# Five changes joined in an attention and mixture-of-experts kernel: scan order, row buffers, weight loads, result numbering, final sum

**Profiler page.** The page is one execution under the profiler, slowest core; times in us unless marked ns, Lnnn a source line. Parts: engine busy times, 40 slices in busy tenths (PEclk is TensorE's granted clock), DMA queues, the critical chain, the costliest instruction groups (busy, mean ns, idle before and its releaser), DMA issues.

```text
span 329.4 us, 4309 instructions
## 1 busy us (share of the span) xinstructions
PE 248.2 (75%) x1312; PEld 198.5 (60%) x1312; DVE 172.8 (52%) x500; ACT 109.2 (33%) x254; POOL 154.1 (47%) x205
## 2 busy tenths in 40 slices
PE   6749904947958995375989999999979938980680
PEld 6424803724616664355978888888969828970570
DVE  4359995869784850022556664333423311337495
ACT  3482580149528225011122222234434321230032
POOL 6019299207277777775375444444435421551000
PEclk9987975978795999578899999999999996995597
DMA  6999999950022323436778898898888873268922
GB/s 223 362 341 341 347 386 389 422 215 0 19 99 99 113 100 124 142 134 174 265 263 281 288 314 304 297 356 296 312 298 271 317 176 94 82 202 285 334 77 96
DMA packets 45511, 76.05 MB, mean 231 GB/s; under 512 B 4720, under 2 KB 37040, under 8 KB 45488
## 3 DMA queue, kind: packets, MB, share of 16 engines
q1 hardware_dynamic: 39920, 60.35, 55.4%
q0 software_dynamic: 5568, 15.42, 12.5%
HBM read 44.08 MB, written 31.67 MB: 230 GB/s over the span
## 4 chain that ended last, share of the span: by engine, by line
PE 30%; DMA 23%; DVE 16%; issue 13%; POOL 11%; ACT 4%; SPq 2%; POOLq 0%; ACTq 0%; DVEq 0%
DMA y_rows<-zbuf,early 11%; POOL x_slots L472 9%; DMA early<-x_slots 8%; PE bank L641 5%; PE bank L799 4%; PE bank L810 4%; PE bank L802 4%; PE bank L809 4%; DVE stats L894 3%; PE bank L658 3%; PE bank L649 3%; PE bank L817 2%; PE bank L870 1%; DMA rows<-y_rows 1%; ACT rows L558 1%
## 5 line engine op out<-in xcount | busy, mean ns | idle before, releaser
L494 POOL DMA_INDIRECT y_rows<-zbuf,early x64 | 61.6, 963 | 77.5 <-DVE zbuf L1152 75.7
L1152 DVE COPY zbuf<-bank 128x256 f32<-128x256 f32 x66 | 28.0, 425 | 79.4 <-PE bank L810 70.1
L607 ACT ACTIVATE hT<-bank 128x128 f32<-128x128 f32 x66 | 18.3, 278 | 120.8 <-PE bank L802 120.8
L472 POOL DMA_INDIRECT x_slots<-rows,slot_i x48 | 47.7, 993 | 19.9 <-issue 13.7
L799 PE MATMUL bank<-xT,w_sb 128*128 128x128 f32 x264 | 42.8, 287 | 5.0 <-issue 5.0
L1145 DVE COPY xT<-bank 128x256 f32<-128x256 f32 x66 | 27.5, 417 | 30.3 <-PE bank L817 29.9
L817 PE MATMUL bank<-ident,early 128*128 128x128 f32 x128 | 26.7, 291 | 20.1 <-DMA early<-x_slots 19.7
L802 PE MATMUL bank<-xT,w_sb 128*112 128x128 f32 x264 | 41.3, 281 | 0.0
L809 PE MATMUL bank<-w_sb,hT 128*128 128x256 f32 x132 | 40.9, 392 | 0.0
L810 PE MATMUL bank<-w_sb,hT_r 112*128 112x256 f32 x132 | 40.8, 391 | 0.0
L799 PEld LDWEIGHTS bank<-xT,w_sb 128*128 128x128 f32 x264 | 37.2, 203 | 5.2 <-issue 5.2
(11 more groups left out here) (173 smaller groups left out, 375.5 us busy)
## 6 DMA issues: line engine op xcount, KB each, us to landing
w_sb<-pairs SPq DMA_DIRECT2D x32, 752.0 KB, 6.3
x_slots<-hidT SPq DMA_DIRECT2D x8, 1056.0 KB, 12.7
early<-x_slots SPq DMA_DIRECT2D x64, 132.0 KB, 3.6
y_rows<-zeros SPq DMA_DIRECT2D x6, 1024.0 KB, 10.9
rows<-y_rows SPq DMA_DIRECT2D x3, 1024.0 KB, 6.0
rows<-y_rows SPq DMA_DIRECT2D x8, 384.0 KB, 6.8
x_sb<-x SPq DMA_DIRECT2D x4, 256.0 KB, 3.7
y_rows<-zbuf,early POOLq DMA_INDIRECT x64, 5.0
```

The costliest lines, as they stand in the source:

```text
L472: pool.indirect_dma_start(x_slots, bass.IndirectOffsetOnAxis(ap=slot_i[:, c, k:k + 1], axis=0), xrow[b][:, j, k, :], None).then_inc(sent[k ...
L494: pool.indirect_dma_start(y_rows, bass.IndirectOffsetOnAxis(ap=src.bitcast(U32), axis=0), yS[:, s % 8, :], None).then_inc(scat[s % 8], 16)
L1152: dve.tensor_copy(yS[:, s % 8, :], y_b[s % 2][:, 0:C]).then_inc(y_done, 1)
```

**Timings so far.**

| what | us |
|---|---|
| time, median of 3 runs (lowest to highest) | 331.36 (328.91 to 334.17) |
| the profiled execution: its own time / its span | 331.19 / 329.4 |
| busy: TensorE / its weight loads / VectorE / ScalarE / GpSimd | 248.2 / 198.5 / 172.8 / 109.2 / 154.1 |
| GpSimd's sends to `x_slots`, 48, busy | 47.7 |
| GpSimd's scatters to `y_rows`, 64 (those of ordinary experts), busy | 61.6 |
| expert loop after the last rows were sent: from, to | 153.8, 295.5 |
| from there to the end of the span | 33.9 |
| shares of the chain that ended last | PE 30%, DMA 23%, DVE 16%, issue 13%, POOL 11% |

**Task.**

```python
# x: 2 x 512 tokens, 256 channels
x = x + _layernorm(attn(_layernorm(x)))
x = x + _layernorm(ffn(_layernorm(x)))

def attn(x):                       # per batch of 512 tokens
    ct = concat([shifted(x), x])                       # 512 channels
    re, im = pairs of sigmoid(relu(ct @ W_act.T))
    mag = sqrt(re*re + im*im);  m = cummax(mag, time)
    re_p, im_p = associative_scan(complex product, (re/m, im/m), time)
    r = sigmoid(relu(ct @ W_rec.T))
    return (kv @ W_val.T) * r ** 4

def ffn(x):                        # 64 experts, each token goes to 6
    probs = softmax(x @ gate_w.T);  top 6, weights normed to sum 1
    routed = sum over the 6 of weight * (silu(x @ w1[e].T) @ w2[e].T)   # 176 hidden
    shared = (silu(g) * u) @ shared_down.T                              # 352 hidden
    return routed + shared
```

**Patch.** Five things change together.

- Attention order: batch 0's down sweep comes before batch 1's running maximum; batch 1's down sweep is on VectorE alone; the first half's choice of experts and slots is placed between the block scan and the last three levels of batch 1; on TensorE, ScalarE and GpSimd the logits, row copies and first sends move ahead to match.
- Row buffers: the token number of each row is copied to `token_i` when the row is turned, and the next load into the row buffer waits for that copy instead of the scatter.
- Weights: the row staging buffers `rows0` and `rows1` hold eight more pairs once the sends are out, so the loads are issued at other steps; the extra blocks' weights go into the space of the attention weights, at step 12.
- Numbering: a token's result row is numbered by partition, then block, so that a group is 8 KB of consecutive DRAM per partition.
- Final sum: TensorE takes its first group (k = 2) early, then k = 1 and 0, and adds VectorE's partial sum with an identity matmul for all pairs but the first; ten and five matmuls whose result is not used run before. Statistics and the norm read PSUM there.

```diff
+        attw = sb("attw", [P, 8 * KC * P])
+        wx = attw[:, 0:PW]
+        w_at = [w_sb[:, j, :] for j in range(RING)] + [r[:, PW * j:PW * j + PW] for r in (rows0, rows1) for j in range(4)]
+        token_i = sb("token_i", [P, 16], I32)
...
+        def home(q):
+            return q if q < 2 * RING else q % RING
+        def loaded(q):
+            return 16 * (1 + (q >= 2 * RING) + (q >= 3 * RING))
...
# SP
-            yr = y_rows[0:YTRASH].rearrange("(k c p) d -> p k c d", k=TOPK, c=NT)
+            yr = y_rows[0:YTRASH].rearrange("(k p c) d -> p k c d", k=TOPK, c=NT)
...
+            sp.wait_ge(sent_first, 16 * TOPK * TB)
+            for q in range(RING, RING + 4):
+                load_pair(q)
...
             for s in range(E - 8):
-                if s == E - 2 * RING + 2:
+                if s == 12:
                     load_extra()
-                if s % 2 and s // 2 + RING < E // 2:
+                sp.wait_ge(token_done, s + 1)
+                load_rows(s + 8)
+                if s % 2 and s < RING:
+                    load_pair(s // 2 + RING + 4)
+                if s % 2 and RING <= s < 3 * RING:
+                    sp.wait_ge(y_ps, s + 1 - RING)
+                    load_pair(s // 2 + RING + 4)
+                if s % 2 and 4 * RING <= s < 6 * RING:
                     sp.wait_ge(y_ps, s + 1)
                     load_pair(s // 2 + RING)
-                sp.wait_ge(scat[s % 8], scattered(s))
-                load_rows(s + 8)
...
# POOL
-            pool.wait_ge(blocks_done, 1)
-            for dist in UP[::-1]:
-                level(1, CUT + dist - 1, dist)
-            pool.wait_ge(share_done, 2)
...
-            positions(1)
...
             send(0)
+            pool.wait_ge(kv_done, 2)
+            positions(1)
             pool.wait_ge(pos_done, 4)
             send(1)
...
                 pool.wait_ge(y_done, s + 1)
-                src = xz[:, s - X0, C:C + 1] if is_extra(s) else xg[:, expert(s) % 8, C:C + 1]
-                pool.indirect_dma_start(y_rows, bass.IndirectOffsetOnAxis(ap=src.bitcast(U32), axis=0),
+                pool.wait_ge(token_done, s + 1)
+                pool.indirect_dma_start(y_rows, bass.IndirectOffsetOnAxis(ap=token_i[:, s % 16:s % 16 + 1].bitcast(U32), axis=0),
                                         yS[:, s % 8, :], None).then_inc(scat[s % 8], 16)
...
# ACT
             gate_z(1)
-            first_inv(1)
             gate_r(0)
             gate_r(1)
+            first_inv(1)
...
                 if b == 0:
+                    copy_rows(0)
                     gate_r(2)
                     gate_r(3)
                     gate_silu(0)
-                    copy_rows(0)
...
-                normalise(6 + p, in_work, work, 2 * p, first=0, n=2)
+                normalise(6 + p, in_work, in_sum if p else in_work, 2 * p, first=0, n=2)
...
# PE
-            gate_up(0)
             pe.wait_ge(w_in["gate"], 16)
             pe.wait_ge(y_mul, 2)
             logits(0)
+            gate_up(0, (0,))
+            pe.wait_ge(consts, 15)
+            rank(0)
+            gate_up(0, (1,))
             pe.wait_ge(kv_done, 2)
-            pe.wait_ge(share_done, 3)
             pe.wait_ge(z_th, 4)
             product_v(2)
-            pe.wait_ge(consts, 15)
-            rank(0)
             product_v(3)
...
+            def add_rows(k, c, rows):
+                return pe.matmul(in_sum(c), diag[:, c, k, :], rows, start=(k == 2 and c % 2 == 0),
+                                 stop=(k == 0 and c == 1))
+            pe.wait_ge(h_done, 2 * NB)
+            for _ in range(KEEP):
+                pe.matmul(h_b[0][:], ident[:], x2nT[:, 0, 0:T], start=True, stop=True)
...
+            pe.wait_ge(ya_in[LOW], 16)
+            for _ in range(KEEP // 2):
+                pe.matmul(h_b[0][:], ident[:], x2nT[:, 0, 0:T], start=True, stop=True)
+            pe.wait_ge(ya_in[2], 16)
+            for c in range(NT):
+                add_rows(2, c, ya[2][:, c, :])
             for p in range(4):
-                pe.wait_ge(yb_in[p], 32)
+                pe.wait_ge(yb_in[p], 16)
                 for c in (2 * p, 2 * p + 1):
-                    for k in range(LOW):
-                        mm = pe.matmul(sum_b[p][:, C * (c % 2):C * (c % 2) + C], diag[:, c, k, :], yb[c][:, k, :],
-                                       start=(k == 0), stop=(k == LOW - 1))
+                    for k in (1, 0):
+                        mm = add_rows(k, c, yb[:, k, c, :])
+                if p:
+                    pe.wait_ge(high_done, 1)
+                    pe.matmul(in_sum(2 * p), ident[:], work[:, 2 * p, :], start=False, stop=False)
+                    mm = pe.matmul(in_sum(2 * p + 1), ident[:], work[:, 2 * p + 1, :], start=False, stop=True)
                 mm.then_inc(sum_ps, 1)
...
# DVE
             scan_blocks(0)
+            for dist in UP[::-1]:
+                level(0, 3 * dist - 1, T, dist)
+            dve.tensor_copy(nt0[:, 0:1], nt0[:, 0:1]).then_inc(kv_done, 1)
             dve.wait_ge(z_sq, 4)
             dve.tensor_scalar(Z[:, :, 1, :], Z[:, :, 1, :], 1.0, None, ALU.add).then_inc(z_plus, 1)
             running_max(1)
-            for dist in UP[::-1]:
-                level(0, 3 * dist - 1, T, dist)
-            dve.tensor_copy(nt0[:, 0:1], nt0[:, 0:1]).then_inc(kv_done, 1)
             residual(0)
             columns(0)
             dve.wait_ge(share_done, 2)
             scan_blocks(1)
-            dve.tensor_copy(nt0[:, 0:1], nt0[:, 0:1]).then_inc(blocks_done, 1)
-            for dist in UP[::-1]:
-                level(1, 3 * dist - 1, CUT, dist)
+            choose(0)
+            level(1, 3 * UP[-1] - 1, T, UP[-1])
+            place(0)
+            for dist in UP[-2::-1]:
+                level(1, 3 * dist - 1, T, dist)
             dve.tensor_copy(nt0[:, 0:1], nt0[:, 0:1]).then_inc(kv_done, 1)
-            choose(0)
-            place(0)
...
+                src = xz[:, s - X0, C:C + 1] if is_extra(s) else xg[:, expert(s) % 8, C:C + 1]
+                dve.tensor_copy(token_i[:, s % 16:s % 16 + 1], src.bitcast(I32)).then_inc(token_done, 1)
```

More of the change, by code:

```diff
@@ L66, in moe_block @@
         pace = sb("pace", [P, 1])
-        wact_sb = sb("wact_sb", [P, 2 * KC, 2, P])
-        wrec_sb = sb("wrec_sb", [P, 2 * KC, C])
+        attw = sb("attw", [P, 8 * KC * P])
+        wact_sb = attw[:, 0:4 * KC * P].rearrange("p (k m c) -> p k m c", k=2 * KC, m=2)
+        wrec_sb = attw[:, 4 * KC * P:8 * KC * P].rearrange("p (k c) -> p k c", k=2 * KC)
+        wx = attw[:, 0:PW]
         wval_sb = sb("wval_sb", [P, 2, C])
@@ L88, in moe_block @@
         LOW = TOPK // 2
-        ya = {k: rows0[:, NT * C * n:NT * C * (n + 1)].rearrange("p (c d) -> p c d", c=NT)
-              for n, k in enumerate(range(LOW, TOPK))}
-        yb = [rows1[:, LOW * C * c:LOW * C * (c + 1)].rearrange("p (k d) -> p k d", k=LOW) for c in range(NT)]
+        ya = [r[:, NT * C * n:NT * C * (n + 1)].rearrange("p (c d) -> p c d", c=NT)
+              for r in (rows1, rows0) for n in range(LOW)]
+        yb = rows1[:, 0:2 * NT * C].rearrange("p (k c d) -> p k c d", k=2, c=NT)
         def scan_part(n, k):
@@ L179, in moe_block @@
         share_done = sem("share_done")
-        blocks_done = sem("blocks_done")
         z_plus = sem("z_plus")
@@ L205, in moe_block @@
         init_done = sem("init_done")
+        sent_first = sem("sent_first")
         sent = [sem(f"sent{k}") for k in range(TOPK)]
+        token_done = sem("token_done")
         ext_done = sem("ext_done")
@@ L213, in moe_block @@
         xg_in = [sem(f"xg_in{j}") for j in range(8)]
-        w_ld = [sem(f"w_ld{j}") for j in range(RING)]
+        w_ld = [sem(f"w_ld{j}") for j in range(2 * RING)]
         w_ext = [sem(f"w_ext{n}") for n in range(EXTRA)]
@@ L224, in moe_block @@
         scat = [sem(f"scat{j}") for j in range(8)]
-        ya_in = {k: sem(f"ya_in{k}") for k in ya}
+        ya_in = {k: sem(f"ya_in{k}") for k in range(2, TOPK)}
         yb_in = [sem(f"yb_in{p}") for p in range(4)]
@@ L228, in moe_block @@
         diag_done = sem("diag_done")
+        high_done = sem("high_done")
         sum_ps = sem("sum_ps")
@@ L270, in in_work, with in_x, in_sum @@
             return work[:, c, :]
+        def in_x(c):
+            return x_sb[:, c, :]
+        def in_sum(c):
+            return sum_b[c // 2][:, C * (c % 2):C * (c % 2) + C]
         def in_row(c):
@@ L283, in _ @@
                 sp.dma_start(x_sb[:, 2 * k:2 * k + 2, :], xt[:, 2 * k:2 * k + 2, :]).then_inc(x_in[k], 16)
-            sp.dma_start(wact_sb[:], w_act).then_inc(w_in["wact"], 16)
-            sp.dma_start(wrec_sb[:], w_rec).then_inc(w_in["wrec"], 16)
+            sp.dma_start(wact_sb, w_act).then_inc(w_in["wact"], 16)
+            sp.dma_start(wrec_sb, w_rec).then_inc(w_in["wrec"], 16)
             sp.dma_start(wval_sb[:], w_val).then_inc(w_in["wval"], 16)
@@ L302, in load_pair @@
             def load_pair(q):
-                sp.dma_start(w_sb[:, q % RING, :], pairs[q]).then_inc(w_ld[q % RING], 16)
```

(92 more changed lines are left out.)

**Forecast.** GpSimd's sends bound the stretch up to the expert loop, TensorE the loop; in the tail TensorE waits for the last rows. Sum: 331.4 - 10 (sends) - 13 (loop) - 1 (tail) = 307 us, range 299 to 316.

**Effect.** Run time went down by 8.2%.

| | before | after |
|---|---|---|
| time, median of 10 runs each (lowest to highest), us | 330.53 (327.41 to 334.17) | 303.41 (300.99 to 306.25) |
| ratio of times, 95% interval | | 0.918 (0.913 to 0.923) |
| profiled execution: own time / span, us | 331.19 / 329.4 | 306.61 / 304.6 |

All five changes together make the kernel 27 us faster. The profiled execution of after took 3 us more than the median, so its span is only 24.8 us shorter; it is split by three marks: the start of the last send, the start of the last step's last result matmul, the end of the span.

What follows compares the result with a forecast made beforehand.

Steps and rivals of the forecast that it cites:

- loop term: Expert loop, paced by TensorE: row buffers 5.5, extra weights' wait 5.0 and low clock 2.5 us go, 13 us saved.
- The slots: Before the expert loop: the first half's slots come near 77 us, 10 us earlier.
- The sends: Up to the loop: sends start 10 us earlier, the loop one for one; second half's ready near 108 us, only just.
- The tail: After the loop: three additions gone from VectorE give 1 us; fillers and third group fill TensorE's wait for last rows.
- The rival: Loop and second sends: DMA engines cannot feed faster, batch 1's levels delay sends; 330 us; chance of within 2%, 0.05.

**Why the prediction was right, and where its terms missed.**

The prediction was 307 us (299 to 316), faster with 0.93; the median is 303.4 us. The direction, the three stretches (up to the last send, expert loop, tail) and their order by size were right. Of the three terms, 10 + 13 + 1 us, the profiled execution shows 8.0 + 16.8 + 0. That the sum comes so close is in part luck: a loop term that was too small stood beside a tail, and in this execution sends, that were too large.

**The main cause of the outcome is one wait in the queue that issues the DMAs.** Before, each row load waited for the scatter of the results of eight steps earlier to land, and it stood in the same in-order queue as all weight loads. In the loop that queue waited 74 us in 36 waits for scatters. With the row load bound to the copied token numbers instead, and nothing else changed, the kernel took 313.5 us in place of 332.0, and the loop, from the last send to the last result matmul, fell from 145.7 to 129.0 us: the same length as with all five changes.

**The step that failed: how the loop's term was made up.** The prediction counted 5.5 us of row waits for the row buffers and, for the weights, 5.0 us of one long wait and 2.5 us of low clock behind it, as two savings with two causes, 13 us. In truth the weights of the two extra blocks (for experts with more than 128 tokens) were late because they were issued behind row loads that waited for scatters; with the row buffers alone the last of them left 3.0 us ahead of the product that needs it, where before it had left 2.1 us after TensorE began to wait, and the wait vanished. The weight changes alone gained 6 us (326.0 against 332.0) and took 4.5 us off the loop, but on top of the others nothing: the loop is 129.0 us with the row buffers alone and with row buffers, weights and order together. The term was also too small, 16.8 us against 13: the list of waits shows less than the steps lost. Before, from 160 us on, 13 steps took 2.26 us or more where an undisturbed one takes 1.97, 16.8 us more in all. Three of them, around the extra blocks' rows and weights, lost 8.8 us, where the prediction had 7.5; the ten others lost 8.0 us, where it had 5.5, and some of these ten have no idle time listed. After, no step in that stretch took longer than 2.05 us.

**The slots.** The places in the table for the first half's rows were forecast near 77 us and came at 77.1 us, by the two mechanisms named: VectorE's last scan levels of batch 0 no longer run beside GpSimd, and the choice of places goes ahead of three levels of batch 1. Batch 0's last four levels took 13.9 us beside GpSimd and 5.9 us after the change, without it; one added wait that keeps GpSimd back, and nothing else, made them 5.9 us and the kernel 326.7 us against 333.0. The Trainium skill's page "SBUF — State Buffer", section "Who interferes with whom", says that a VectorE instruction with two inputs in SBUF contends with a GpSimd instruction that reads SBUF, and that the order of issue decides which of the two blocks; the trace agrees, with a 0.39 us operation that took 2.42 us beside a GpSimd operation that had started before it, and ended 0.24 us after that one.

**The sends.** The term was 10 us, and the executions lie on both sides of it: with all five changes the last send left 8.0 us earlier in the profiled execution, and 11.7 us earlier in that of the kernel that only leaves out five unused matmuls in the tail, behind the sends. The prediction had the second half's sends ready near 108 us, "but only just". In the first execution its slots came at 111.0 us, while the first half's sends had gone out by 108.9 us, and about 2.5 us were lost between the halves: batch 1's chain had not got shorter, its slots were ready at 109.9 us before. In the second they came at 107.3 us, and 0.5 us was lost. Part of the difference is TensorE's clock ahead of the sends: the product that ends batch 0's scan took 5.3 us at a granted clock of 0.57 in the first and 3.7 us at 1.00 in the second. What decided between the two stays open. With the order alone, where only this term acts, the last send left 8.3 us earlier, the kernel took 322.8 us against 332.0, and the loop kept its 145.4 us: a start that is earlier ends earlier by as much.

**The tail.** Forecast 1 us, measured 0. The last three pairs of token blocks did get cheaper: from VectorE's first sum to the end it is 14.95 us in place of 16.85. But the first sum comes 19.6 us after the last result matmul in place of 17.6. The prediction had the fillers (matmuls whose result is not used) and the matmuls of TensorE's third group of results fit into TensorE's wait for the last rows, which ended 12.7 us after the last result matmul before; with them ahead, the first pair's matmuls started only after some 17.7 us (an estimate: the third group starts at 14.2 us and is 16 of the 32 matmuls that took 7.07 us). Taking five fillers out did not change the sum's time: the clock they had held fell to 0.50, and the kernel took 302.6 us, within the spread of the 303.4.

**The rival, that the DMA engines could not feed the loop faster while the second sends start no earlier,** fell, though narrowly: in a stretch of 30.6 us the DMA engines were busy 0.99 of the time at 327 GB/s, while TensorE had no gap, and the second half's slots came 1.1 us later than before in the profiled execution, but their sends began 8.1 us earlier (at 111.75 us in place of 119.81).

Not tried: the numbering by itself, and the order and row buffers without the weights. That the weights add nothing rests on the equal loop (129.0 us) with and without them.

**What to carry to other kernels.**

Look at the waits of the engine that issues the DMAs, not only at those of the bottleneck: one wait in an in-order queue delays everything behind it, so two stalls that name different transfers can be a single saving, and must not be added. Where a buffer is freed by something small that a slow transfer still reads, copy the small thing out and free the buffer. When an engine's operations are several times longer than the same ones elsewhere in the trace, see what the other engines did in just those microseconds; an order in which they take turns can be worth more than the work they share.

**What the runs showed of the hardware.**

- Reading the results back moved 425 GB/s with the DMA engines fully busy (277 to 280 us after), where the rows of a partition lie together, 8 KB; before, with 1 KB pieces and the engines as busy, it was 347 GB/s (305 to 307 us). The tail did not get shorter by it.
- Without the last five fillers the third group's matmuls, after 3.1 us of idleness, ran their first 3 us or so at the 1.2 GHz level; with them they ran at full clock. What the fillers saved they cost.
- Two executions whose code differs only in the tail were granted different clocks long before it: from 44 to 48 us TensorE had 0.57 in one, where it had stood 3.4 us before, and 1.00 in the other, where it had stood 2.0 us. The idle time alone does not decide it: ahead of the same product for batch 1 TensorE stood 4.9 us in both, and had 0.53 over the product in the one (82.3 to 88.9 us) and 0.69 in the other (80.7 to 85.9 us). By the last send the two were 3.6 us apart.
